# Taking the row maxima off the own tiles in four parts, with another tile order in the last query chunk

**Trace summary.** How to read it: one execution, slowest core, us unless ns; L and a number is a source line. 1 busy time by engine, 2 the same in 40 slices (tenths; PEclk the granted TensorE clock), 3 DMA queues, 4 the chain that set the end, 5 groups by cost and what they waited for, 6 DMA issues and landing times. The chain is left out here.

```text
span 2704.8 us, 44976 instructions
## 1 busy us (share of the span) xinstructions
PE 2396.9 (89%) x16280; PEld 1132.9 (42%) x16280; DVE 1835.0 (68%) x4873; ACT 1317.3 (49%) x1541; POOL 691.4 (26%) x1022
## 2 busy tenths in 40 slices
PE   5838999899999899999989998998999669989998
PEld 3412433433443343343334334343434436656666
DVE  4848887887788788878878887887885343322213
ACT  2512665466466546646654664665467223332232
POOL 1552332322233222323331322333133120000000
PEclk9956999999999999999999999999999879999999
DMA  5875234343423343442334344233421330001000
GB/s 178 276 216 113 66 67 101 68 101 87 89 64 69 83 86 88 96 90 64 71 82 86 76 107 87 69 71 83 86 69 30 77 109 23 9 17 62 8 8 16
DMA packets 459095, 219.64 MB, mean 81 GB/s; under 512 B 246902, under 2 KB 448122, under 8 KB 458874
## 3 DMA queue, kind: packets, MB, share of 16 engines
q1 hardware_dynamic: 367514, 175.71, 27.9%
q10 hardware_dynamic: 91360, 41.05, 5.7%
HBM read 133.22 MB, written 83.02 MB: 80 GB/s over the span
## 5 line engine op out<-in xcount | busy, mean ns | idle before, releaser
L1107 DVE TENSOR_REDUCE mx<-sc_ps 128x1 f32<-128x512 f32 (+5 forms) x2368 | 1257.9, 570 | 292.7 <-PE sc_ps L845 275.2
L981 ACT ACTIVATE pr<-st_ps 128x1024 f32<-128x1024 f32 x1024 | 1000.0, 1022 | 715.3 <-PE st_ps L865 466.9
L845 PE MATMUL sc_ps<-ks,qs 96*128 96x512 bf16 (+3 forms) x2432 | 724.8, 361 | 101.2 <-DMA ks<-k_parts 30.1
L865 PE MATMUL st_ps<-qs,ks 99*128 99x512 bf16 (+3 forms) x2304 | 612.2, 348 | 9.0 <-DMA qs<-mt 4.6
L892 PE MATMUL o_ps<-pr,vs 128*32 128x512 f32 (+4 forms) x5120 | 567.3, 532 | 0.5 <-ACT pr L981 0.5
L1055 POOL COPY pw<-pr 32x128 f32<-32x128 f32 (+3 forms) x752 | 230.0, 306 | 1107.9 <-ACT pr L981 1008.5
L845 PEld LDWEIGHTS sc_ps<-ks,qs 96*128 96x128 bf16 x2432 | 196.7, 97 | 639.3 <-DVE mx L1107 269.0
L865 PEld LDWEIGHTS st_ps<-qs,ks 99*128 99x128 bf16 x2304 | 216.2, 100 | 200.3 <-ACT pr L981 77.8
L1496 PE MATMUL hp_ps<-x1t,w1s 128*128 128x512 f32 x512 | 232.1, 606 | 20.2 <-ACT hid L1572 17.0
L1572 ACT ACTIVATE hid<-hp_ps,b1s 128x512 f32<-128x512 f32 x128 | 86.1, 686 | 273.6 <-PE hp_ps L1496 273.4
L1693 DVE SCALAR_TENSOR_TENSOR y<-op_ps,wb,y 128x256 f32<-128x256 f32 x60 | 24.9, 478 | 280.2 <-PE op_ps L1510 280.2
(11 more groups left out here) (153 smaller groups left out, 1675.1 us busy)
## 6 DMA issues: line engine op xcount, KB each, us to landing
near<-skewed_rows SPq DMA_DIRECT2D x32, 1280.0 KB, 7.2
skewed_rows<-band_rows ACTq DMA_DIRECT2D x98, 220.5 KB, 2.9
skewed_rows<-band_rows ACTq DMA_DIRECT2D x117, 147.0 KB, 2.0
k_parts<-parts SPq DMA_DIRECT2D x64, 192.0 KB, 3.4
qs<-q_parts SPq DMA_DIRECT2D x192, 64.0 KB, 2.6
ks<-k_parts SPq DMA_DIRECT2D x144, 64.0 KB, 2.4
ks<-k_parts SPq DMA_DIRECT2D x48, 192.0 KB, 6.4
v_ones<-vst SPq DMA_DIRECT2D x64, 136.0 KB, 2.3
```

The lines of the kernel that those rows point to most:

```text
L845: mm = pe.matmul(bank[:, a - lo:e - lo], qs[0:KR, qc, h, q0:q0 + P], ks[0:KR, kind, h, a:e], start=(i == 0), stop=True, skip_group_check=True)
L865: mm = pe.matmul(st[:, h, a - CH * qc:e - CH * qc], ks[:, kind, h, P * kt:P * kt + P], qs[:, qc, h, a - CH * qc:e - CH * qc], start=(i == ...
L981: act.activation(pr[:, n % PRB, 2 * pair:2 * pair + 2, :], st[:, 2 * pair:2 * pair + 2, :], ACT.Exp).then_inc(s_exp, 1)
L1107: ins = dve.tensor_reduce(mx[:, row, place:place + 1], bank[:, a:e], AX.X, ALU.max)
```

**Timings so far.**

| | us |
|---|---|
| median of 3 runs (lowest, highest) | 2705.2 (2704.5, 2707.57) |
| the profiled execution, its own time | 2706.88 |
| its span in the trace | 2704.8 |
| TensorE matmul busy | 2396.9 (89%) |
| VectorE busy | 1835.0 (68%) |
| ScalarE busy | 1317.3 (49%) |
| GpSimd busy | 691.4 (26%) |

**Task.**

```python
q, k, v = proj(Wq, bq), proj(Wk, bk), proj(Wv, bv)      # (B, H, S, HD)
idx = jnp.clip(pos[None, :] - pos[:, None], -20, 20) + 20
rk2, rv2 = rel_k[idx], rel_v[idx]
attn1 = jnp.einsum('bhqd,bhkd->bhqk', q, k)
attn2 = jnp.einsum('bhqd,qkd->bhqk', q, rk2)
attn = jax.nn.softmax((attn1 + attn2) / scale, axis=-1)
w1 = jnp.einsum('bhqk,bhkd->bhqd', attn, v)
w2 = jnp.einsum('bhqk,qkd->bhqd', attn, rv2)
x = (w1 + w2).transpose(0, 2, 1, 3).reshape(B, S, E)
```

**Change tried.**

- `take_off` works on one own tile of the four heads instead of all four tiles at once. Two parts run at the start of the chunk; the third runs after the band of the first own tile, the fourth after the band of the second. TensorE waits for the part of the tile that it transposes.
- The last chunk's own tiles 12 to 15 stand at steps 4 to 7 instead of 2, 5, 6 and 8. With that `NEAR` is 4 instead of 5, and `END` 8 instead of 9.
- The corners are split after step 8 instead of step 11.
- A "t" job hands its bank back after the sum, ahead of the product with the reciprocal; the store waits for the products by a semaphore of its own.

```diff
-                 [0, 1, 12, 2, 3, 13, 14, 4, 15, 11, 5, 6, 7, 8, 9, 10]]
+                 [0, 1, 2, 3, 12, 13, 14, 15, 4, 11, 5, 6, 7, 8, 9, 10]]
         NEAR = ORDER[QC - 1].index(TPC - 1) + 1
         END = ORDER[QC - 1].index(QT - 1) + 1
...
-                sp.wait_ge(s_taken, val(go, NJ, NJ + (AT_B + JB.index(JWT[-1]) + 1 if sum(go) < B * NG - 1 else AT_A + len(JWT))))
+                sp.wait_ge(s_ready, val(go, QC, QC))
...
                 if own:
-                    pe.wait_ge(s_less, val(go, QC, qc + 1))
+                    pe.wait_ge(s_less, val(go, QT, kt + 1))
...
-            def take_off(go, qc):
-
-                pool.wait_ge(s_mready, val(go, QC, qc + 1))
-                pool.sem_inc(s_seen, 1)
-                own = near[:, qc % 2, :, HP:HP + P]
-                pool.tensor_tensor(own, own, mneg[:, :].unsqueeze(2).to_broadcast([P, HG * TPC, P]), ALU.add
+            def take_off(go, qc, i):
+
+                if i == 0:
+                    pool.wait_ge(s_mready, val(go, QC, qc + 1))
+                    pool.sem_inc(s_seen, 1)
+                own = near[:, qc % 2, i:HG * TPC:TPC, HP:HP + P]
+                pool.tensor_tensor(own, own, mneg[:, i:HG * TPC:TPC].unsqueeze(2).to_broadcast([P, HG, P]), ALU.add
                                    ).then_inc(s_less, 1)
-                pool.wait_ge(s_less, val(go, QC, qc + 1))
+                pool.wait_ge(s_less, val(go, QT, TPC * qc + i + 1))
                 pool.sem_inc(s_seen, 1)
...
             def chunk(go, qc, following):
-                take_off(go, qc)
+                for i in range(2):
+                    take_off(go, qc, i)
                 for i in range(QT):
                     if QT * qc + i in BAND:
                         band(go, QT * qc + i)
-                    if i == 11 and following:
+                    if ORDER[qc][i] in (TPC * qc, TPC * qc + 1):
+                        take_off(go, qc, ORDER[qc][i] - TPC * qc + 2)
+                    if i == 8 and following:
                         split_corners(*following)
...
-                                      ALU.add).then_inc(s_summed, 1)
+                                      ALU.add).then_inc(s_taken, 1)
                     dve.wait_ge(s_rcp, val(go, QC, n + 1 - QC))
-                    dve.wait_ge(s_summed, val(go, QC, n + 1 - QC))
-                    ins = dve.tensor_tensor(out, out, rcp[:, TPC * n:TPC * n + TPC, :].unsqueeze(3).to_broadcast([P, TPC, HG, HD]),
-                                            ALU.mult)
+                    dve.wait_ge(s_taken, val(go, NJ, at + 1))
+                    dve.tensor_tensor(out, out, rcp[:, TPC * n:TPC * n + TPC, :].unsqueeze(3).to_broadcast([P, TPC, HG, HD]),
+                                      ALU.mult).then_inc(s_ready, 1)
+                    return
...
-                wait(dve, s_less, val(go, QC, qc))
+                wait(dve, s_less, val(go, QT, TPC * qc))
```

More of the change, by code:

```diff
@@ L497, in attention @@
          s_row, s_st, s_exp, s_pv, s_pw, s_oc, s_rcp, s_out, s_pwz, s_seen, s_copied, s_less, s_held,
-         s_turned, s_summed) = [sem(n) for n in (
+         s_turned, s_ready) = [sem(n) for n in (
              "v_loaded", "q_mid_loaded", "q_last_loaded", "k_end_loaded", "k_near_loaded", "k_rest_loaded",
@@ L503, in attention @@
              "rows_copied", "max_taken_off", "load_held",
-             "rel_turned", "rel_added")]
+             "rel_turned", "outputs_ready")]
         s_near = [sem(f"near_loaded{i}") for i in range(2)]
```

**Estimate beforehand.** The prediction took the stream of score jobs between TensorE and VectorE to set the pace. It summed 2705.2 - 25.5 (key waits) + 3 (late tiles) - 2 (hand-over and split) = 2681 us, range 2667 to 2699.

**Outcome.** Faster: a run takes 2.8% less time than it did.

The kernel after the change took 2630.9 us (median of 6 runs, 2624.2 to 2636.3), the kernel before 2706.4 us (6 runs, 2700.3 to 2712.4): a ratio of 0.972, with a 95% interval of 0.970 to 0.974. That is 75.5 us less.

What follows compares the result with a forecast made beforehand.

Steps and rivals of the forecast that it cites:

- The way: Whole kernel: the change makes it faster, from 2705.2 to 2681 us; chance of faster 0.82.
- The step that failed: Attention stage: the earlier bank hand-over and the corner split were put together at 2 us of gain.
- Key loads: Last chunk of a group: loads one step earlier remove nearly all 30.1 us of TensorE's key waits, giving VectorE 25.5 us.
- The take-off: Attention stage, GpSimd: cutting 32 take-offs of 3.61 us into 128 of 0.9 to 1.1 us saves nothing by itself.
- waits for tiles 14 and 15: Last chunks: tiles 14 and 15 follow directly, so the second part may be late; 3 us added for all eight groups.
- The way to the other side: Last chunks: GpSimd 2 us late for two tiles in each of 8, key loads no help; about 2715 us; slower 0.08.

**Why the prediction was wrong.**

The way was right, the size was not: 25 us less were forecast, 75.5 us less were measured, and 2630.9 us lies below the range of 2667 to 2699.

**The main cause.** About half of the gain is the corner split, moved from step 11 to step 8. At step 11 GpSimd ran it beside VectorE's splitting of the row maxima, and VectorE's tiny instructions stood still until GpSimd's had ended: 64.3 us for work that takes 22.4 us alone. With the split alone put back after step 11 the kernel took 2665.0 us against 2630.9; with it alone moved to step 8 in the kernel before, 2664.4 against 2706.4. The other half is the earlier key loads: with them alone one step later the kernel took 2666.0 us. With both put back it took 2703.8 us, as much as the kernel before.

**The step that failed.** The prediction put the earlier bank hand-over and the corner split together at 2 us of gain, with no row behind it. The split alone is worth 34 to 42 us. The step took VectorE's busy time as given and looked only at what VectorE waited for. The loss lay in the busy time: an instruction of 16 elements that takes 175 ns in one chunk and 2.11 us in another counts as busy all the while, and no list of waits has it under GpSimd's name. The trace before had two signs of it. A mean of 598 ns for 16 elements stands far above the 253 ns that a reduction of 96 elements takes. And TensorE waited 32.2 us, in 23 waits, for the parts of the maxima, more than the 30.1 us for keys that the prediction did price.

**Key loads: right, but too small.** The prediction said that TensorE's 14 waits for keys, 30.1 us, would go when the loads start a step earlier, and 2.0 us in 3 waits are left. As the price it took what VectorE lost behind one of these waits, 2.17 us idle for 2.56 us waited, 85%, so 25.5 us. With the loads alone one step later 28.0 us of waits came back, VectorE stood idle for banks 37.1 us longer, and the kernel took 35.2 us more: 1.26 us for each microsecond waited. This is net of 9.2 us that TensorE then waited less for the take-off's parts. Only the first bank behind the wait had been counted. Behind the same wait, which ends at 907.62, TensorE's granted clock is half, and VectorE stands idle for 1.61 us more at the next bank (the kernel before: us, TensorE's busy time, granted clock, DMA; then start us, length us, [idle before]):

```profile
908.00:910.00 2.00, 2.00 (x10) 0.50 0.00 0
```

```profile
910.41 0.56 DVE L1107 TENSOR_REDUCE mx<-sc_ps 128x1 f32<-128x96 f32 x2 [1.61 <-PE sc_ps L845]
```

The granted clock falls to half behind 12 of the 14 waits of the kernel before. How much of the higher price is the clock, no run shows.

**The take-off: right that it saves nothing.** The prediction said that four parts save nothing by themselves and that waits for tiles 14 and 15 would cost 3 us. TensorE waits 12.4 us for them in 16 waits. With the take-off in one piece, and all else as after, the kernel took 2621.7 us, less than with the parts; the intervals of the two touch, so 9 us is only the difference of medians.

**The way to the other side** was that own tiles in a row would make GpSimd late by 2 us for two tiles in each of the 8 last chunks, and the kernel slower, 2715 us. GpSimd is late for two in each (16 waits), but by 12.4 / 16 = 0.8 us, and the earlier keys outweigh it.

**Left open.** The earlier bank hand-over was not tried alone. The trace shows that it acts: TensorE's idle time ahead of the score matmuls that ends with VectorE's work on such a bank fell from 19.1 us to 10.6 us. What that is worth in time isn't shown. With the split and the loads put back, the sum of it, the parts and the order can't be told from zero (0.9975 to 1.0004), which leaves room for a few microseconds each way, and the parts' waits are mostly gone there (3.2 us).

**What to carry to other kernels.**

Where one engine is the pace, compare its instructions of one shape with each other: a mean far above the shortest is time lost inside the busy share, and the instruction of another engine that ends just before it ends names the cause. Put GpSimd's long SBUF work where VectorE reads its operands from PSUM or only reduces, not beside a short chain on SBUF that TensorE waits for: beside the maxima reductions, where the split runs after the change, nothing was lost: the 70 reductions of 352 elements from PSUM that lie wholly within one of its instructions take 521 ns on average, as do the 152 clear of it. A wait of TensorE of 2 to 3 us should be priced above its length when the granted clock is half behind it; here it was 35.2 us for 28.0.

**What the runs showed of the hardware that was not expected.**

- VectorE instructions on 128 x 16 elements of SBUF take 175 ns alone, and up to 2.11 us (a subtraction) beside GpSimd's subtraction of 64 x 1024 elements, which takes 2.12 us itself; so nearly the whole of the other's length was lost, not a share. A reduction from SBUF that lay wholly within the same subtraction kept its 0.25 us, in all 16 chunks of the kernel before where it did. Reductions from PSUM keep theirs too (352 elements: 521 ns within the split's instructions and clear of them, in the kernel after).
- GpSimd need not work on VectorE's tiles for it: its subtraction of 1.89 us between two spare tiles made VectorE's take 1.86 us instead of 175 ns.
- After TensorE had been idle for 2.14 us its granted clock was 0.50 for the next 3.4 us (1010.4 to 1013.8 us in the kernel before), and 1.00 ahead of it.
